# An attention stage with its stacked rows interleaved, one pair of loads issued from another engine, and its loop written out

### Which function is being tuned?

```python
def attention(x, context, context_mask, Wq, Wk, Wv, Wo):
    q = (x @ Wq).reshape(B, N, HEADS, hd).transpose(0, 2, 1, 3)
    k = (context @ Wk).reshape(B, M, HEADS, hd).transpose(0, 2, 1, 3)
    v = (context @ Wv).reshape(B, M, HEADS, hd).transpose(0, 2, 1, 3)
    scores = jnp.einsum('bhid,bhjd->bhij', q, k) * scale
    scores = jnp.where(context_mask[:, None, None, :], scores, max_neg)
    out = jnp.einsum('bhij,bhjd->bhid', softmax(scores), v)
    return out.transpose(0, 2, 1, 3).reshape(B, N, DIM) @ Wo

def ffn(xf, Wg, bg, W1, b1, W2, b2):
    score = softmax(xf @ Wg + bg)
    gate, idx = score.max(-1), score.argmax(-1)
    pos = ...   # place of the token in its expert's queue, kept while pos < cap
    h = relu(einsum('ecd,edh->ech', buf, W1) + b1[:, None, :])
    y = einsum('ech,ehd->ecd', h, W2) + b2[:, None, :]
    return where(keep, y[idx, safe_pos] * gate, 0)

x = x + attention(layernorm(x), ctx, mask, ...)
x = x + ffn(layernorm(x), ...)
```

### Which lines change?

The blocks of the stack are interleaved: block i takes the rows i, i+6, i+12 and so on of the 96, where it took rows 16i to 16i+15. The rows of Q and of K are permuted alike, so the products are the same. The K loads become six of 256 KB where they were three of 768, 512 and 256 KB. The two loads of the maxima's rows are issued by ScalarE, between two of its casts, where SyncE issued them behind the stack's loads. The loop of the attention stage goes: all 36 steps are written out. The waits' counts follow (13 loads of 16 for a stack, where there were 10).

```diff
@@ -46,6 +46,7 @@
 NOWHERE = float(4 * NT)
 SLOTS = ((0, 0), (0, 1), (0, 2), (1, 0), (1, 1), (2, 0))
 KROWS = len(SLOTS) * HD
+STACK = 16 * (2 * len(SLOTS) + 1)
 VW = HD + 1
 ROW = D + 4
 MC = HID // P
@@ -91,6 +92,11 @@
     nc.tensor.matmul(out, a[0], b[0], start=first, stop=False)
     nc.tensor.matmul(out, a[1], b[0], start=False, stop=False)
     return nc.tensor.matmul(out, a[0], b[1], start=False, stop=last)
+
+
+def slot_rows(stack, i):
+
+    return stack[i:KROWS:len(SLOTS), :, :]
 
 
 class Chain:
@@ -123,19 +129,9 @@
         self.j, self.n = None, self.n0 + times * self.per_loop
 
 
-def steps(eng, do, chain=None, first=-3, loop=(1, 13), last=NG):
-
-    start, times = loop
-    for c in range(first, start):
-        do(Step(c))
-    with eng.Fori(0, times) as j:
-        if chain:
-            chain.enter(j)
-        do(Step(start, j))
-        do(Step(start + 1, j))
-        if chain:
-            chain.leave(times)
-    for c in range(start + 2 * times, last + 1):
+def steps(eng, do, chain=None, first=-3, last=NG):
+
+    for c in range(first, last + 1):
         do(Step(c))
 
 
@@ -326,22 +322,14 @@
                     if st.has(-1):
                         wait_apart(sp, s2_done, st.n(4 * G, 0))
                     for i, (a, b) in enumerate(SLOTS):
-                        sp.dma_start(Qs[p][i * HD:(i + 1) * HD, :, :],
-                                     dr["qparts"][p, a].rearrange("(d h) t -> d h t", h=H)).then_inc(stack_loaded[p], 16)
-                    for r0, n in ((0, 3), (3, 2), (5, 1)):
-                        sp.dma_start(Ks[p][r0 * HD:(r0 + n) * HD, :, :],
-                                     dr["kparts"][p, 0:n].rearrange("a (d h) t -> (a d) h t", h=H)).then_inc(stack_loaded[p], 16)
+                        sp.dma_start(slot_rows(Qs[p], i), dr["qparts"][p, a].rearrange("(d h) t -> d h t", h=H)).then_inc(stack_loaded[p], 16)
+                        sp.dma_start(slot_rows(Ks[p], i), dr["kparts"][p, b].rearrange("(d h) t -> d h t", h=H)).then_inc(stack_loaded[p], 16)
                     row = dr["maskrow"].rearrange("(g b) s -> g (b s)", b=G)[st.n(1, 1) if st.j is None else bass.ds(st.n(1, 1), 1)]
                     row = row.rearrange("(a t) -> a t", a=1) if st.j is None else row
                     sp.dma_start(Ks[p][KROWS:KROWS + 1, :, :],
                                  row.rearrange("a (h t) -> a h t", h=1).broadcast_to([1, H, T])).then_inc(stack_loaded[p], 16)
                 if st.has(0):
                     p = st.par(0)
-                    wait_apart(sp, mparts_ready, st.n(1, 0, 1))
-                    for i in range(2):
-                        sp.dma_start(Qs[p][KROWS + 1 + i:KROWS + 2 + i, :, :], Mparts[:, i, :]).then_inc(mrows_loaded[p], 16)
-                if st.has(0):
-                    p = st.par(0)
                     if st.has(-2):
                         wait_apart(sp, x1_stored[p], st.half(16, -2, 16))
                         wait_apart(sp, dispatched[p], st.half(16 * G, -2, 16 * G))
@@ -355,7 +343,7 @@
                 if st.has(2):
                     p = st.par(2)
                     if st.has(0):
-                        wait_apart(sp, stack_loaded[p], st.half(160, 0, 160))
+                        wait_apart(sp, stack_loaded[p], st.half(STACK, 0, STACK))
                     for i in range(2 * DC):
                         name, c = ("qparts", "kparts")[i // DC], i % DC
                         wait_apart(sp, low_ready, st.n(2 * DC, 2, i + 1))
@@ -478,6 +466,12 @@
                     last = nc.scalar.copy(dst[:, b, :, 0:HD], v_bank[i][:, b * D:(b + 1) * D].rearrange("p (h w) -> p h w", w=HD))
                 last.then_inc(v_kept, 1)
 
+            def load_maxima(st):
+                p = st.par(0)
+                wait_apart(act, mparts_ready, st.n(1, 0, 1))
+                for i in range(2):
+                    nc.scalar.dma_start(Qs[p][KROWS + 1 + i:KROWS + 2 + i, :, :], Mparts[:, i, :]).then_inc(mrows_loaded[p], 16)
+
             def high_of_x(st, c):
                 act.wait_ge(xT_done, st.n(2, 2, c + 1))
                 if c == 0 and st.has(1):
@@ -503,6 +497,8 @@
                     nc.scalar.activation(Mparts[:, 0, :], psA[0][0:H, :], ACT.Copy, scale=-1.0).then_inc(m_high_kept, 1)
                 if st.has(2):
                     high_of_x(st, 1)
+                if st.has(0):
+                    load_maxima(st)
                 if st.has(1):
                     keep_values(st, 1)
                 if st.has(2):
@@ -1000,7 +996,7 @@
                 if not st.has(1) or t == G:
                     return
                 if t == 0 and k == 0:
-                    pe.wait_ge(stack_loaded[st.par(1)], st.half(160, 1, 160))
+                    pe.wait_ge(stack_loaded[st.par(1)], st.half(STACK, 1, STACK))
                     pe.wait_ge(v_kept, st.n(2, 1, 2))
                 elif t == 0 and k == 1 and st.has(2):
                     pe.wait_ge(rest_ready, st.n(4, 2, 2))
```

### What did one profiled run look like?

One profiled execution on the slowest core, in us unless ns is written; L12 is line 12 of the kernel. 1 busy time (PEld: TensorE's weight loads), 2 busy tenths in 40 slices (PEclk: granted clock), 3 DMA queues, 4 the chain that ended last, 5 costly groups with the idle time before them and its releaser, 6 DMA issues. The chain is left out here.

```text
span 2436.5 us, 50244 instructions
## 1 busy us (share of the span) xinstructions
PE 1978.5 (81%) x17795; PEld 1664.9 (68%) x17795; DVE 1407.7 (58%) x3499; ACT 1155.1 (47%) x2049; POOL 649.8 (27%) x676
## 2 busy tenths in 40 slices
PE   3577867867878678678786888586999999999998
PEld 3456656655666566566665666465899898998997
DVE  6356655655666466566664666454656655655663
ACT  2244434544544355345443454343655546555553
POOL 3023322423333233333432333110221111112122
PEclk8588878988889789798897888786999999999999
DMA  9987866777667767776786667622222223223220
GB/s 245 230 178 153 151 144 153 155 147 142 158 147 146 152 157 151 144 152 156 151 153 142 155 149 126 132 81 69 90 95 101 89 72 121 86 67 122 71 90 32
DMA packets 203689, 320.11 MB, mean 131 GB/s; under 512 B 16966, under 2 KB 185535, under 8 KB 197392
## 3 DMA queue, kind: packets, MB, share of 16 engines
q1 hardware_dynamic: 191248, 286.32, 51.3%
q0 software_dynamic: 12288, 31.48, 5.6%
HBM read 201.04 MB, written 118.00 MB: 131 GB/s over the span
## 5 line engine op out<-in xcount | busy, mean ns | idle before, releaser
L625 DVE TENSOR_REDUCE M<-psS 128x4 f32<-128x512 f32 x512 | 350.4, 687 | 414.7 <-PE psS L1012 401.0
L539 ACT ACTIVATE PT<-psS,group_scale 128x512 f32<-128x512 f32 x512 | 344.1, 696 | 393.8 <-PE psS L995 390.7
L995 PE MATMUL psS<-Qs,Ks 99*128 99x128 bf16 x2048 | 220.9, 236 | 286.1 <-DMA Qs<-Mparts 279.1
L995 PEld LDWEIGHTS psS<-Qs,Ks 99*128 99x128 bf16 x2048 | 154.1, 106 | 331.0 <-issue 224.0
L422 POOL TENSOR_TENSOR parts<-deep,parts 128x512 bf16<-128x512 f32 x128 | 148.5, 1161 | 640.2 <-ACT parts L468 640.2
L1192 POOL DMA_INDIRECT out_dram<-yo,ids x128 | 134.4, 1050 | 634.3 <-DVE yo L1310 603.6
L1227 ACT ACTIVATE hf<-psH,bias 128x512 f32<-128x512 f32 x256 | 176.6, 690 | 263.6 <-PE psH L93 227.8
L91 PE MATMUL psY<-w_high,h_high 128*128 128x256 f32 x1024 | 288.7, 282 | 0.0
L92 PE MATMUL psY<-w_high,h_low 128*128 128x256 f32 x1024 | 286.4, 280 | 0.0
L93 PE MATMUL psY<-w_low,h_high 128*128 128x256 f32 x1024 | 285.9, 279 | 0.0
L1252 DVE TENSOR_TENSOR h_low<-hf,h_high 128x512 fp32r<-128x512 f32 x256 | 177.3, 692 | 149.1 <-ACT h_high L1230 149.1
(11 more groups left out here) (187 smaller groups left out, 4283.6 us busy)
## 6 DMA issues: line engine op xcount, KB each, us to landing
Qs<-qparts_dram SPq DMA_DIRECT2D x192, 256.0 KB, 9.5
qparts_dram<-parts SPq DMA_DIRECT2D x64, 384.0 KB, 5.4
kparts_dram<-parts SPq DMA_DIRECT2D x64, 384.0 KB, 2.8
Ks<-kparts_dram SPq DMA_DIRECT2D x32, 768.0 KB, 19.0
rows_dram<-empty_row SPq DMA_DIRECT2D x16, 1040.0 KB, 16.8
rows<-rows_dram SPq DMA_DIRECT2D x32, 520.0 KB, 3.7
wide<-in_x SPq DMA_DIRECT2D x32, 512.0 KB, 4.2
Ks<-kparts_dram SPq DMA_DIRECT2D x32, 512.0 KB, 20.6
```

Source lines behind the costliest of these rows:

```text
L539: nc.scalar.activation(PT[t % 2][:, 4 * k:4 * k + 4, :], psS2[k % 2][:], ACT.Exp, scale=group_scale[st.par(0)][:, t:t + 1]).then_inc(exp_d ...
L625: nc.vector.tensor_reduce(M[:, t, 4 * k:4 * k + 4], psS1[k % 2][:], AX_X, ALU.max).then_inc(max_done, 1)
L995: last = nc.tensor.matmul(psS2[k % 2][:, i, :], Ks[p][0:r, h, t * S:(t + 1) * S], Qs[p][0:r, h, t * S:(t + 1) * S], start=True, stop=True)
```

### How fast was the old version?

| what | value |
|---|---|
| device time, median of 2 runs | 2448.24 us (2437.4 to 2459.09) |
| span of the profiled execution | 2436.5 us |
| TensorE matmul, busy | 1978.5 us, 81% |
| VectorE, busy | 1407.7 us, 58% |
| ScalarE, busy | 1155.1 us, 47% |
| GpSimd, busy | 649.8 us, 27% |
| mean granted TensorE clock | 0.888 |
| median time to landing, one Q block of the stack (256 KB) | 9.5 us |
| median time to landing, three K blocks (768 KB) | 19.0 us |

### What was expected?

It took TensorE in the attention stage as bound by waits for the stack and the loop's jump; removing 279 + 78 + 60 us and keeping 66 took 351 from 2448, giving 2097; predicted 2095 us, 8 in 10 between 1990 and 2205.

### Faster or slower?

The edit saved 12.0% of the run time.

The kernel after takes 2151.39 us (median of 2 runs, 2150.93 to 2151.84) against 2448.24: a ratio of 0.880, 95% interval 0.870 to 0.890. The two runs of the kernel before took 2437.4 and 2459.09 us; sixteen later ones took 2432.07 to 2444.28, so against those the gain is some 286 to 288 us and not 297. The span of its profiled execution is 2150.0 us, 286.5 less than before, and the mean granted clock is 0.934 where it was 0.888.

What follows compares the result with a forecast made beforehand.

Steps and rivals of the forecast that it cites:

- this mechanism: Stack loads: 16 neighbouring partitions per transfer hold DMA at 144 GB/s; six apart, 250 GB/s lands 3.1 MB in 12.6 us.
- 66 us of waits kept: Attention stage: 2 us of TensorE wait a step stays after the change, some 66 us in all.
- The wait is really one for the stack: Before a step's first scores by key, TensorE's 279.1 us in 30 waits for the maxima's rows are for the stack.
- The jump: At line 861, opening a step, 77.6 us in ten waits are the loop's jump back, which straight steps remove.
- The clock: After the wait TensorE runs at 0.56 clock; without it about 3 us a step return, some 60 us in all.
- the forecast's sum: Attention stage: 279, 78 and 60 us removed, some 66 us kept, so 351 us off 2448.
- little: Issuing the maxima from ScalarE alone gains little, since scores by query need the stack, ahead in the same queue.
- The feared opposite case: Spread rows no faster, twelve issues add 2 us a step, straight code stalls on 36 steps: about 2510 us; slower 0.03.

### Why was the forecast right in direction and 56 us too low?

**The main cause is where a load's rows lie.** The kernel after, with only its stack rows moved back to 16 neighbours a load, takes 2576.49 us instead of 2151; with the rows three apart it takes 2301.11. From the first issue of a stack (the rows of Q and K that the scores are computed from) to the scores that need all of it, one step of each takes 30.8 us with neighbours, 22.8 with rows three apart and 17.4 with rows six apart, for the same bytes in the same twelve loads and the same number of packets (205247 a kernel). The DMA engines are about full in all three; what changes is what they move in that time: 131 to 132, 158 to 199, and 202 to 310 GB/s. The kernel before, whose K loads held up to 48 rows, stood at 26.5 us and 136 to 150 GB/s. TensorE has about 14.7 us of other work in that time (14.78 busy in the step before, 14.68 in the step after), and the rest was the wait that set the step. With the loads and rows of before, the other two parts of the change (the maxima from ScalarE and the straight steps) take 2427.2 us, 0.4% under the kernel before.

The forecast named this mechanism. It had the stack landed after some 14.6 us (3.1 MB at 250 GB/s, and 2 us) with 66 us of waits kept; the scores came at 17.4 us and 62.2 us of waits for the maxima stayed. It assumed that every load before filled 16 neighbouring rows, though the K loads filled up to 48: with 16 in all of them the kernel takes 2576.49 us, with the K loads as before 2427.2.

The Trainium skill, "SBUF — State Buffer", in its section on the DMA port swizzle, says that a transfer's bandwidth goes by how many of 16 ports its partitions reach, and gives 16 neighbours four ports and 104 GB/s at 1 MiB. The 131 to 132 GB/s of the neighbours, which hold other transfers too, lie a quarter above it. By its table of partitions, rows three apart reach 8 ports in the first 48 rows and 12 in the others, rows six apart 13 or 14 (the expectation ahead of that run had 12 to 13). As an estimate from these counts, three apart should stand close to six apart, near 2180 us; the kernel took 2301.11, 150 above six apart and 275 below neighbours. The runs show that the spread counts, and do not show that the ports are why.

**"The wait is really one for the stack" held.** The forecast read TensorE's wait for the maxima as one for the stack ahead of them in the queue. With the maxima on their own queue and the straight steps, but the stack's loads as before, TensorE still waited 279.6 us for the maxima and 55.6 for the stack's last load. With the loop alone written out it waited 377.0 us, and the kernel took 0.7% more than before.

**The jump was mis-sized: 78 us in the sum, 17 us measured.** The forecast added the stall of TensorE at the loop's jump back to the waits for the stack as if it were apart from them. It fell inside the stack's landing: before, a step with a jump idled 7.27 and 2.11 us, one without 11.37. With the loop alone written out nothing was won; with the loop put back into the kernel after, 17 us were lost (2168.11 against 2151.39, with runs from 2156.98 to 2177.48). The sum of the idle time came out all the same, because stall and wait lay under the same landing and went with it: with the spread rows in and the loop kept, the two held 121.8 us where they had held 356.7. So the total was right, and its parts were not. The stall itself also shrank, from 77.6 us in 10 waits to 47.5 in 11, when the stack's rows were spread. That fits a jump that has to fetch its instructions over the same full DMA engines, but no run shows the fetch: the trace of before counts two instruction packets between 826 and 838 us, around one stall, and does not say for which engine. The Trainium skill, "Runtime: NRT & Kernel Launch", on instruction fetch, says that a taken branch out of the fetched window waits for a DMA fetch and that straight code is prefetched; the row of the jump, which is there with the loop and gone without it, agrees.

**The clock is the term that failed: 60 us were to come back, 10 did.** The forecast took it that the half clock goes with the long wait. It did not. After a wait of 11.37 us the granted clock had been at half for some 8 us; after a wait of 1.89 us it still fell from 1.00 to 0.50 and was back to 1.00 by 753 us, after some 6 us at half. TensorE's busy time in the stage fell from 1168 to 1159 us. This is most of the miss. By the profiled executions 286.5 us were won of the 351 in the forecast's sum: 50 are missing here, and 11 in the idle time, where 357 us of waits less 66 kept make 291 and 280 were measured; the last 3 or 4 lie outside both.

**The maxima on ScalarE's queue: "little" was about 27 us.** On top of the spread rows with the loop kept, the own queue took the kernel from 2195.2 to 2168.11 us; on top of the straight steps without the spread, from 2455.94 to 2427.2. The kernel with the loop spreads over 20 us, so the first is 27 within some 10. The own queue lets one kind of scores start before the stack is whole, and SyncE no longer waits for the maxima ahead of its next loads; no run tells the two apart. The two issues on ScalarE cost nothing that shows: it is 1151.9 us busy, before 1155.1.

**The feared opposite case did not come:** in it the spread rows move no faster, the more numerous issues lengthen the load and straight code stalls at every step, for 2510 us. The issues of a stack do last longer (the last starts at 735.06, 7.7 us after the first, where before it was 4.3), but they end before the data has landed, and straight code shows no stall of its own. The 2510 are 62 us above before, which is the 2 us a step alone; 36 stalls of some 7.8 us, added as the forecast added its own, would have come to some 280 us where 78 were.

### What carries over to other kernels?

When DMA engines are full and move half of what they move elsewhere, look at which partitions each transfer touches before looking at queues: here a free permutation of rows was worth 425 us, and the queue and the loop together, without it, 0.4%. It is not the ceiling either: with the rows six apart the engines moved up to 310 GB/s, and with the transfers just behind the stack 374 (747 to 750 us). Two idle rows of one engine add up as gains only if they do not cover the same transfer; read them step by step, in order of time, before summing them. Do not book the clock's return for a wait that is shortened and not removed, unless a row of your trace shows the full clock behind so short a wait.

### What did the runs show of the hardware?

- While the stack's loads filled the DMA engines, small transfers from other queues landed late too. The maxima's two rows of 16 KB, on ScalarE's own queue, took a median of 15.9 us to land with neighbouring rows and 7.8 with spread rows; GpSimd's row scatters 21.9 and 8.9. SyncE's loads of x, 512 KB each, took 4.4 us in both. These are the DMA issues of a window with neighbours, and of the same window after (KB each, median us to landing):

```profile
rows_dram<-xr,sloti POOLq DMA_INDIRECT x52, 21.9
Qs<-Mparts ACTq DMA_DIRECT2D x26, 16.0 KB, 15.9
```

```profile
rows_dram<-xr,sloti POOLq DMA_INDIRECT x68, 8.9
Qs<-Mparts ACTq DMA_DIRECT2D x34, 16.0 KB, 7.8
```

- Behind each of five waits of 1.35 to 2.44 us in a row in the kernel after (700 to 871 us) the granted clock fell to between 0.50 and 0.63. In the kernel before, two waits of this length, each some 16 us after a stall at the jump, went differently: behind 2.11 us at 853.19 the clock stayed at 1.00 (853 to 862 us), behind 2.23 us at 949.92 it was 0.58 (952 to 955 us). What tells the two apart was not tried.
